# Outputs of a chunked delta-rule attention formed once per 128 tokens instead of once per 32

## The chip, the cores and the metric

The kernel runs on the 8 cores of one Trainium2 chip. Each core takes two rows of the batch (2 sequences of 512 tokens with 256 channels); the cores share nothing. The metric is device time in microseconds of the slowest core. Lower is better.

## The reference, cut to what matters

Four layers with residuals: an attention with decay, a mixture-of-experts layer (MoE), a delta-rule attention, and the same MoE again. The change is in the delta-rule attention:

```python
q = x @ Wq; k = x @ Wk; k = k / max(norm(k), 1e-12)      # 8 heads of 32
v = silu(x @ Wv); beta = sigmoid(x @ Wb)
def step(S, inp):                                          # one token
    Sk = einsum('bhk,bhkv->bhv', kt, S)
    S  = S + einsum('bh,bhk,bhv->bhkv', bt, kt, vt - Sk)
    ot = einsum('bhk,bhkv->bhv', qt, S)
o = layernorm(all ot) * ln_w + ln_b
```

All of it is in float32. The MoE after it has 16 routed and 2 shared experts, computed for all tokens and weighted.

## The kernel before

The program has two blocks. The second one holds the delta attention of both rows and three passes of MoE work: pass 0 is the first MoE of row 1, passes 1 and 2 are the second MoE of rows 0 and 1. Every engine follows one order written out by hand, `SCHEDULE_2`, in which each name is a step (`key_state.0.5` is that step for row 0, chunk 5) and `+n` stands for n items of expert work. Each engine runs its part of each step in that order and never changes it, so an instruction that waits on a semaphore holds up everything behind it on its engine.

The attention of a row is worked in 4 tiles of 128 tokens (i) and 16 chunks of 32 tokens (g, c = g % 4). It first prepares all tiles (`project`, `turn`, `pairs`), then inverts a 32x32 triangular matrix per chunk and head on VectorE (`invert`, `cross`), then forms each chunk's solved keys and values (`apply`), and then runs the chain over the 16 chunks:
- `key_state`: PE adds the solved keys (`kbT`) times the state `S` into the bank KS (L1596, two matmuls for the two halves of the heads); ScalarE copies 32 rows of KS into `VP` (L1707).
- `query`: PE forms the outputs of 32 tokens in the bank OB: `values` of the chunk before (L1616, 8 matmuls, one per head, stationary 32 columns of `pT`), then queries times the state (L1610, two matmuls with 32 stationary columns).
- `update`: PE adds keys times values to the bank SP (L1626, two matmuls); VectorE masks it to the blocks of the heads and so makes the next `S` (L1820). At c = 3 also the next tile's solved values (L1583, after the update) and the last `values` of the tile; ScalarE then copies OB to the output tile `O` (L1712).

`finish` (five parts) normalises a tile of outputs and adds it to the residual, on VectorE with a square root on POOL (GpSimd).

`pT` comes from `pairs`. There POOL has spread the queries over four heads during `turn` (L1879, two instructions of 128x512 per tile); PE multiplies keys by these in 32x32 blocks of tokens (L1555, `khT`, 8 matmuls of 32 stationary columns, besides 8 with `kbT` for the matrix to invert); VectorE masks the products (L1750).

What lies around the chains: while row 0 is prepared and inverted, PE works on pass 0. After pass 0 the chain of row 0 runs with the preparation of row 1 between its steps and then with `invert.1`; there is no expert work in this stretch (about 424 to 508 us in the profile). Then pass 1 starts, its ranking of experts (L509 to L514, VectorE) is followed by `apply.1` and the chain of row 1, with expert items between the steps (524 to 605 us), and pass 2 ends the kernel. An item of expert work on PE is `g`, `u` (L363) or `d` (L400); `d` waits for POOL's `lo` (L483), a subtraction of 128x512 once per expert.

A float32 matmul of the program stands as two matmul records and two weight loads in the trace, so "x4" at L1610 is two matmuls.

Of the kernel before, what the change touches and what calls it, by code (L numbers as in the profile page):

```python
# [30 lines left out]
           "same16": 128, "same32": 128, "heads4": 4, "causal": DQ, "nhalf": 32}  # L31
# [141 lines left out]
def hybrid_layers(nc, x, maa, maa_w1, maa_w2, decay_w1, decay_w2, time_decay, u_col, w_rkvo, ln_a,  # L173
# [10 lines left out]
    with ctx:  # L184
# [1202 lines left out]
        with ExitStack() as stack:  # L1387
            sem = Sems(stack)

            def t(name, shape, dt=f32):  # L1390
# [10 lines left out]
            KX, QX = (tile_of[i].rearrange("p (a h n) -> p a h n", a=NH, h=4) for i in (1, 3))  # L1401
# [11 lines left out]
            VP, S = t("vp", [P, 4, C]), t("d_s", [P, NH, P])  # L1413

            KH, KHT, KBT, QT, PT = ([t(f"{n}{row}", shape) for row in range(ROWS)] for n, shape in (
                ("kh", [P, NT, C]), ("khT", [P, NH, T]), ("kbT", [P, NH, T]), ("qT", [P, NH, T]), ("pT", [P, NT, DH, DQ])))

            UT, O = KHT, N
            ostats, omv, ove = (t(n, [P, NT, k]) for n, k in (("ost", 6), ("omv", 2), ("ove", 2)))

            d_chain, vp_zero = sem("dve_chain"), sem("values_cleared")
            ld_delta, ld_eye, stored = sem("delta_loaded"), sem("eye_loaded"), sem("outputs_stored")
            D = [sem.group(f"d{row}", "zero kx xt vb kb vbb ov orr kc qk sq ss rn kh pt turn exp a st0 st1 mat inv tst mul "
# [24 lines left out]
            def ring_of(step):  # L1448
# [11 lines left out]
                                 PT[0][0:E, :, :, :].rearrange("p t h q -> p (t h q)")[:, 0:T], (banks[5], banks[7]))})  # L1460

            with nc.Block() as block:
# [45 lines left out]
                def _(pe):  # L1508
# [37 lines left out]
                    def pairs(row, i):  # L1546
                        pe.wait_ge(D[row]["turn"], 3 * i + 3)
                        pe.wait_ge(D[row]["kx"], 4 * i + 4)
                        pe.wait_ge(D[row]["exp"], i + 1)
                        b = early(row).take(pe, ("ap", row, i))  # L1550
                        for at, left, right in ((0, KBT[row], KX), (C, KHT[row], QX)):
                            for a in range(NH):
                                for c in range(4):
                                    rows, toks = slice(32 * c, 32 * c + 32), slice(i * P + 32 * c, i * P + 32 * c + 32)
                                    last = pe.matmul(b[rows, at + a * P:at + a * P + P], left[:, a, toks], right[:, a, :, rows],  # L1555
                                                     start=True, stop=True)
                        last.then_inc(early(row).filled, 1)
# [20 lines left out]
                    def solved_values(row, i):  # L1578
# [3 lines left out]
                        for a in range(NH):  # L1582
                            pe.matmul(KS[:, a * P:a * P + P], UT[row][:, a, i * P:i * P + P], ident[:, :],  # L1583
                                      start=a == 0, stop=False)

                    def key_state(row, g):
# [8 lines left out]
                        for a in range(NH):  # L1595
                            last = pe.matmul(KS[rows, a * P:a * P + P], KBT[row][:, a, toks], S[:, a, :],  # L1596
# [3 lines left out]
                    def outputs(g):  # L1600
                        return OB[32 * (g % 4):32 * (g % 4) + 32, 0:C]

                    def query(row, g):
                        i, c = g // 4, g % 4
                        if c > 0:
                            values(row, g - 1)
                        elif i > 0:
                            pe.wait_ge(D[row]["os"], i)
                        for a in range(NH):
                            pe.matmul(outputs(g)[:, a * P:a * P + P], QT[row][:, a, g * 32:g * 32 + 32], S[:, a, :],  # L1610
                                      start=a == 0, stop=False)

                    def values(row, g):
                        i, c = g // 4, g % 4
                        for h in range(DH):
                            last = pe.matmul(outputs(g)[:, 32 * h:32 * h + 32], PT[row][:, i, h, :],  # L1616
                                             VP[:, c, 32 * h:32 * h + 32], start=False, stop=h == DH - 1)
                        if c == 3:
                            last.then_inc(D[row]["o"], 1)
# [361 lines left out]
```

## Time and profile before

| | |
|---|---|
| time, median of 3 runs | 716.77 us (715.99 to 729.68) |
| the profiled execution's own time | 713.31 us |
| span of its slowest core (core 6) | 711.5 us |
| spans of the 8 cores | 701.1 to 711.5 us |
| mean granted clock of the two dies | 0.918 and 0.922 |
| PE busy | 618.3 us (87%) |
| VectorE (DVE) busy | 461.2 us (65%) |
| ScalarE (ACT) busy | 232.6 us (33%) |
| GpSimd (POOL) busy | 229.6 us (32%) |

Busy time counts instructions in flight; matmul records overlap, so what a matmul costs is read from the start of one to the start of the next. PEclk is the granted clock of TensorE as a share of full speed: 1.00 is 2.4 GHz, 0.50 is 1.2 GHz.

### The profile page before, as it was taken

How to read it: one execution, taken by the hardware profiler on the slowest of the kernel's cores; microseconds unless marked ns; L12 is line 12 of the kernel's file. 1: busy time of each engine (PE TensorE's matmuls, PEld its weight loads, DVE VectorE, ACT ScalarE, POOL GpSimd, SP SyncE). 2: the span in 40 equal slices, each digit the busy share in tenths (PEclk: the TensorE clock that was granted, in tenths of full speed). 3: DMA queues.
4: the chain of work that ended last, by engine and by line, in shares of the span. 5: the costliest groups of instructions: out<-in, count | busy, mean ns of one | idle time of the engine just before them, and what ended most of it. 6: DMA issues, size and time to landing. Idle time of an engine off the chain costs nothing. (4 is left out here: it accounts for less than half of the span.)

```text
span 711.5 us, 11652 instructions; the slowest of 8 cores (701.1 to 711.5 us)
## 1 busy us (share of the span) xinstructions
PE 618.3 (87%) x4579; PEld 389.3 (55%) x4593; DVE 461.2 (65%) x906; ACT 232.6 (33%) x463; POOL 229.6 (32%) x202
## 2 busy tenths in 40 slices
PE   5799868889899999977899979875788999979996
PEld 2486334655455665554565556653465666645564
DVE  3644887877788887766379963579753554773333
ACT  1232614243433323335432325510222223323332
POOL 1013586814614210028542325520001312322322
PEclk9955988896999999999999999995599999999999
DMA  8700004000011002020332120110212111003210
GB/s 213 231 0 0 1 1 133 2 1 0 1 62 31 30 31 75 16 89 9 92 101 56 45 60 5 22 37 0 59 16 86 37 36 49 23 29 112 69 60 29
DMA packets 35784, 34.71 MB, mean 49 GB/s; under 512 B 19601, under 2 KB 25810, under 8 KB 35218
## 3 DMA queue, kind: packets, MB, share of 16 engines
q1 hardware_dynamic: 35730, 33.98, 16.6%
q8 instruction: 36, 0.59, 0.4%
q14 instruction: 18, 0.15, 0.1%
HBM read 30.69 MB, written 3.28 MB: 48 GB/s over the span
## 5 line engine op out<-in xcount | busy, mean ns | idle before, releaser
L483 POOL TENSOR_TENSOR fb_hp<-fb_h,fb_hp 128x512 f16<-128x512 f32 x54 | 65.0, 1203 | 162.5 <-ACT fb_hp L472 162.5
L400 PE MATMUL bank<-WD,fb_hp 128*128 128x256 f16 x648 | 81.0, 273 | 7.5 <-POOL fb_hp L483 7.1
L570 DVE TENSOR_TENSOR fb_th<-fb_th,fb_spread 128x512 f32<-128x512 f32 x48 | 35.9, 749 | 70.8 <-ACT fb_th L464 56.1
L400 PEld LDWEIGHTS bank<-WD,fb_hp 128*128 128x128 f16 x648 | 61.8, 98 | 29.4 <-POOL fb_hp L483 13.5
L472 ACT CAST fb_hp<-fb_h 128x512 f16<-128x512 f32 x54 | 33.4, 618 | 94.5 <-DVE fb_h L579 94.3
L363 PE MATMUL bank<-fb_xt,WU 128*128 128x512 f16 x216 | 56.7, 396 | 2.2 <-DVE fb_h L579 2.2
L363 PE MATMUL bank<-fb_xt,WG 128*128 128x512 f16 x216 | 56.0, 394 | 0.5 <-DVE fb_xt L500 0.5
L464 ACT ACTIVATE fb_th<-bank,FS 128x512 f32<-128x512 f32 x54 | 37.1, 687 | 52.0 <-PE bank L363 51.8
L281 POOL TENSOR_TENSOR ve<-ve,consts 128x1 f32<-128x1 f32 (+1 forms) x20 | 16.4, 819 | 102.7 <-DVE ve L276 102.7
L579 DVE SCALAR_TENSOR_TENSOR fb_h<-bank,FU,fb_th 128x512 f32<-128x512 f32 x54 | 40.5, 750 | 11.7 <-PE bank L363 8.4
L363 PEld LDWEIGHTS bank<-fb_xt,WU 128*128 128x128 f16 x216 | 21.1, 102 | 28.2 <-issue 4.2
L363 PEld LDWEIGHTS bank<-fb_xt,WG 128*128 128x128 f16 x216 | 21.7, 101 | 19.5 <-issue 3.8
L400 PE MATMUL bank<-WD,gate_down 128*128 128x256 f16 x216 | 27.4, 273 | 3.3 <-DVE gate_down L483 3.3
L1820 DVE TENSOR_TENSOR d_s<-bank,consts 128x256 f32<-128x256 f32 x30 | 12.7, 423 | 27.1 <-PE bank L1626 26.6
L363 PE MATMUL bank<-gate_down,WG 128*128 128x512 f16 x108 | 27.7, 393 | 2.9 <-DVE gate_down L558 2.9
L1596 PE MATMUL bank<-d_s,kbT 128*32 128x128 f32 x128 | 21.9, 298 | 8.4 <-DVE d_s L1820 8.4
L363 PE MATMUL bank<-gate_down,WU 128*128 128x512 f16 x108 | 27.0, 383 | 0.0
L363 PE MATMUL bank<-qT,WU 128*128 128x512 f16 x108 | 26.4, 379 | 0.6 <-DVE fb_h L579 0.5
L400 PEld LDWEIGHTS bank<-WD,gate_down 128*128 128x128 f16 x216 | 20.5, 98 | 10.7 <-DVE gate_down L483 5.0
L363 PE MATMUL bank<-qT,WG 128*128 128x512 f16 x108 | 26.2, 379 | 0.0
L1707 ACT COPY vp<-bank 32x256 f32<-32x256 f32 x32 | 11.6, 362 | 43.1 <-PE bank L1596 42.8
L472 ACT CAST gate_down<-gate_down 128x512 f16<-128x512 f32 x18 | 11.1, 618 | 40.8 <-DVE gate_down L579 40.6
(321 smaller groups left out, 1317.9 us busy)
## 6 DMA issues: line engine op xcount, KB each, us to landing
fb_spread<-fb_weights SPq DMA_DIRECT2D x48, 256.0 KB, 3.3
up<-fa_weights SPq DMA_DIRECT2D x12, 256.0 KB, 3.2
gate_down<-in_gate SPq DMA_DIRECT2D x1, 2304.0 KB, 13.1
up<-in_up SPq DMA_DIRECT2D x1, 2304.0 KB, 20.0
gate_down<-in_down SPq DMA_DIRECT2D x1, 2304.0 KB, 11.5
X<-in_x SPq DMA_DIRECT2D x2, 512.0 KB, 13.9
WR<-in_w_rkvo SPq DMA_DIRECT2D x1, 1024.0 KB, 7.1
gate_down<-fa_weights SPq DMA_DIRECT2D x4, 256.0 KB, 3.3
```

What stands on the lines that cost most here:

```text
L281: pool.tensor_tensor(ve[row][:, a:b, 1], ve[row][:, a:b, 0], K32["nhalf"][:, 0:b - a], ALU.pow)\
L363: last = pe.matmul(bank[:, :], w[:, pw, a, e * EH:e * EH + EH], self.xt[k][:, px, a, :], start=a == 0 and n == 0, stop=a == NH - 1 and n == 2)
L400: last = pe.matmul((YA, YB)[t // 2][:, (t % 2) * C:(t % 2) * C + C], self.hp[:, e % 2, ph, t * P:t * P + P], WD[:, pw, e, :], start=e == 0 ...
L464: act.activation(self.th[:, :], GB[:, :], ACT.Silu, scale=FS[:, e:e + 1]).then_inc(self.s["tanh"], 1)
L472: act.copy(self.hp[:, e % 2, 0, :], self.h[:, :]).then_inc(self.s["hi"], 1)
L483: eng.tensor_tensor(self.hp[:, e % 2, 1, :], self.h[:, :], self.hp[:, e % 2, 0, :], ALU.subtract)\
L570: dve.tensor_tensor(th, th, self.spread[r % SLOTS], ALU.mult).then_inc(self.s["wd"], 1)
L579: dve.scalar_tensor_tensor(self.h[:, :], UBK[:, :], self.up_factor[:, e:e + 1], th, ALU.mult, ALU.mult).then_inc(self.s["h"], 1)
L1596: last = pe.matmul(KS[rows, a * P:a * P + P], KBT[row][:, a, toks], S[:, a, :], start=False, stop=a == NH - 1)
L1707: act.copy(VP[rows, c, :], KS[rows, 0:C]).then_inc(D[row]["vs"], 1)
L1820: dve.tensor_tensor(S[:, :, :], SP[:, 0:C].rearrange("p (a n) -> p a n", a=NH), K32["same32"][:, :].unsqueeze(1).to_broadcast([P, NH, P]), ...
```

## The change

For each tile, the products of keys and queries are no longer formed in 32x32 blocks during `pairs`. In the chain, `query` at c = 0 and c = 1 forms them for the whole 128 tokens of the tile and four heads each: one matmul with 128 stationary and 512 moving columns into OB, which VectorE masks to `PT` with a causal mask of 128x128 (two instructions of 128x512 per tile). `query` at c = 2 does nothing. At c = 3 PE multiplies the tile's queries by the state at the tile's first token, which is now kept in its own half of `S`, and `update` at c = 3 adds all values of the tile in 8 matmuls with 128 stationary and 32 moving columns. `VP` holds a tile's chunks one under the other, so `update` multiplies only 32 rows of keys and values. POOL spreads the queries in `apply` (tile 0) and in `query` at c = 1 (the next tile) instead of in `turn`; it waits for the products of the tile before. `SCHEDULE_2` is unchanged. VectorE's `pairs` is gone; ScalarE frees the bank instead.

```diff
 def pairs(row, i):                                   # PE
-    pe.wait_ge(D[row]["exp"], i + 1)
-    for at, left, right in ((0, KBT[row], KX), (C, KHT[row], QX)):
-        for a in range(NH):
-            for c in range(4):
-                last = pe.matmul(b[rows, at + a * P:at + a * P + P], left[:, a, toks], right[:, a, :, rows], ...)
+    for a in range(NH):
+        for c in range(4):
+            last = pe.matmul(b[rows, a * P:a * P + P], KBT[row][:, a, toks], KX[:, a, :, rows], ...)

 def query(row, g):                                   # PE
-    if c > 0:
-        values(row, g - 1)
-    elif i > 0:
-        pe.wait_ge(D[row]["os"], i)
-    for a in range(NH):
-        pe.matmul(outputs(g)[:, a * P:a * P + P], QT[row][:, a, g * 32:g * 32 + 32], S[:, a, :], ...)
+    if c < NH:
+        if c == 0 and i > 0:
+            pe.wait_ge(D[row]["os"], i)
+        elif c == 1:
+            pe.wait_ge(D[row]["pt"], NH * i + 1)
+        pe.wait_ge(D[row]["qx"], NH * i + c + 1)
+        pe.matmul(OB[:, :], KHT[row][:, c, toks], QX[:, c, :, :], start=True, stop=True).then_inc(D[row]["ptf"], 1)
+    elif c == 3:
+        pe.wait_ge(D[row]["pt"], NH * i + NH)
+        for a in range(NH):
+            pe.matmul(OB[:, a * P:a * P + P], QT[row][:, a, toks], S[:, 0, a, :], start=a == 0, stop=False)

-def values(row, g):                                  # PE, 8 matmuls per chunk
-    last = pe.matmul(outputs(g)[:, 32 * h:32 * h + 32], PT[row][:, i, h, :], VP[:, c, 32 * h:32 * h + 32], ...)
+def values(row, i):                                  # PE, 8 matmuls per tile
+    last = pe.matmul(OB[:, DN * h:DN * h + DN], PT[:, i % 2, h, :], VP[:, i % 2, DN * h:DN * h + DN], ...)

 def update(row, g):                                  # PE
-    last = pe.matmul(SP[...], KH[row][:, i, a * P:a * P + P], VP[:, c, a * P:a * P + P], ...)
+    last = pe.matmul(SP[...], KH[row][rows, i, a * P:a * P + P], VP[rows, i % 2, a * P:a * P + P],
+                     tile_position=(32 * c, 0), ...)

-def pairs(row, i):                                   # VectorE
-    dve.tensor_tensor(PT[row][:, i, :, :], b[:, C:2 * C]..., K32["causal"]..., ALU.mult)
+def query(row, g):                                   # VectorE
+    if c < NH:
+        dve.wait_ge(D[row]["ptf"], NH * i + c + 1)
+        dve.tensor_tensor(PT[:, i % 2, 4 * c:4 * c + 4, :], OB[:, :]..., K32["causal"]..., ALU.mult)

-def turn(row, i):                                    # POOL
-    pool.tensor_tensor(QX[:, a, :, :], ..., ALU.mult)    # twice
+def spread_query(row, i):                            # POOL
+    for a in range(NH):
+        if i > 0:
+            pool.wait_ge(D[row]["ptf"], NH * (i - 1) + a + 1)
+        pool.tensor_tensor(QX[:, a, :, :], ..., ALU.mult).then_inc(D[row]["qx"], 1)
+def apply(row, n):                                   # POOL
+    if n == 0:
+        pool.wait_ge(D[row]["turn"], 3 * NT)
+        if row == 1:
+            pool.wait_ge(D[0]["ptf"], NH * NT)
+        spread_query(row, 0)
+def query(row, g):                                   # POOL
+    if g % 4 == 1 and g < DG - 4:
+        spread_query(row, g // 4 + 1)
```

## Rows read from the trace of the kernel before

**Rows 1.** Busy time by stretch: stretch, length, each engine (instructions), PEclk, DMA share, GB/s
```profile
350.00:418.00 68.00, 63.61 (x414) 37.38 (x415) 53.24 (x110) 20.58 (x34) 24.12 (x21) 1.00 0.32 89
454.00:467.60 13.60, 11.40 (x188) 8.74 (x188) 8.15 (x21) 4.89 (x14) 4.07 (x6) 1.00 0.13 22
467.60:478.20 10.60, 6.67 (x107) 5.25 (x108) 9.86 (x52) 1.46 (x4) 3.92 (x5) 1.00 0.17 51
478.20:500.00 21.80, 10.53 (x108) 8.17 (x105) 19.75 (x55) 1.82 (x5) 2.16 (x4) 0.53 0.00 0
500.00:508.00 8.00, 5.52 (x25) 5.10 (x26) 7.83 (x10) 2.29 (x5) 0.00 (x0) 0.50 0.01 2
524.00:605.00 81.00, 77.77 (x715) 50.48 (x716) 34.87 (x78) 21.14 (x42) 15.11 (x16) 0.98 0.17 49
```

**Rows 2.** Groups of instructions: busy, mean ns of one, idle before and its releaser
```profile
L1879 POOL TENSOR_TENSOR solved<-qT,consts 128x512 f32<-128x512 f32 x16 | 17.9, 1142 | 3.7 <-ACT qT L1667 3.7
L1199 DVE TENSOR_TENSOR ew<-ew,bank 128x512 f32<-128x512 f32 x16 | 11.0, 685 | 3.6 <-PE bank L853 2.3 <-DVE ew L1199 1.3
```

**Rows 3.** Timeline of PE, first sequence: start, length, instructions, idle before
```profile
462.64 0.30 PE L1596 MATMUL bank<-d_s,kbT 128*32 128x128 f32 x1 [0.95 <-DVE d_s L1820]
463.72 0.71 PE L1626 MATMUL bank<-vp,kh 128*128 128x128 f32 x4
...
464.81 0.60 PE L1616 MATMUL bank<-vp,pT 128*32 128x32 f32 x13
465.22 0.30 PE L1596 MATMUL bank<-d_s,kbT 128*32 128x128 f32 x1
...
465.96 0.62 PE L1610 MATMUL bank<-d_s,qT 128*32 128x128 f32 x4
466.52 0.71 PE L1626 MATMUL bank<-vp,kh 128*128 128x128 f32 x4
```

**Rows 4.** Timeline of PE where expert work parts key_state from query
```profile
556.98 0.60 PE L1616 MATMUL bank<-vp,pT 128*32 128x32 f32 x13
...
557.94 0.82 PE L363 MATMUL bank<-fb_xt,WG 128*128 128x512 f16 x3
```

**Rows 5.** Timeline of PE: the key-query half of a pairs step
```profile
447.54 0.65 PE L1555 MATMUL bank<-solved,khT 128*32 128x128 f32 x16
448.02 0.27 PE L1596 MATMUL bank<-d_s,kbT 128*32 128x128 f32 x1
```

**Rows 6.** Timeline of PE: the nearest 512-column float32 matmuls
```profile
444.12 1.95 PE L1525 MATMUL bank<-WKV,solved 128*128 128x512 f32 x4 [0.33 <-DVEq L1754]
445.91 1.05 PE L1529 MATMUL bank<-WQB,solved 128*128 128x264 f32 x4
```

**Rows 7.** One line's instructions (min/median/max ns, first and last start), then PE timeline
```profile
L356 PE MATMUL bank<-WRT,gate_down x16: 254/262/263, 183.2 to 184.8; 128*128 128x16 f32 x16
...
503.91 3.56 PE L356 MATMUL bank<-WRT,fb_x 128*128 128x16 f32 x16 [1.76 <-ACT fb_x L441]
```

**Rows 8.** Timelines of POOL and VectorE where they meet, and one alone
```profile
332.24 3.47 POOL L1879 TENSOR_TENSOR solved<-qT,consts 128x512 f32<-128x512 f32 x2
...
333.39 1.42 DVE L512 TENSOR_TENSOR fb_x<-fb_x,consts 128x1024 bf16<-128x1024 bf16 x1
...
456.66 1.19 DVE L1836 TENSOR_TENSOR N<-N,LNB 128x256 f32<-128x256 f32 x1
457.97 0.42 DVE L1820 TENSOR_TENSOR d_s<-bank,consts 128x256 f32<-128x256 f32 x1
...
520.26 0.69 DVE L512 TENSOR_TENSOR fb_x<-fb_x,consts 128x1024 bf16<-128x1024 bf16 x1
```

**Rows 9.** Timeline of PE in the first expert layer's start
```profile
339.03 0.30 PE L1537 MATMUL bank<-consts,q 128*128 128x128 f32 x1 [1.99 <-DVEq L1740]
```

**Rows 10.** Timelines of PE and VectorE at the last tile of row 0
```profile
490.27 1.06 PE L1616 MATMUL bank<-vp,pT 128*32 128x32 f32 x16
...
492.00 0.42 DVE L1829 BATCH_NORM_STATS2 ost<-N 128x6 f32<-128x256 f32 x1
```

More of the change, by code:

```diff
@@ L1615, in values @@
+                    def values(row, i):
                         for h in range(DH):
[L1616 to L1619, printed above, removed]
+                            last = pe.matmul(OB[:, DN * h:DN * h + DN], PT[:, i % 2, h, :], VP[:, i % 2, DN * h:DN * h + DN],
+                                             start=False, stop=h == DH - 1)
+                        last.then_inc(D[row]["o"], 1)
@@ L1625, in update @@
                             for a in range(NH):
-                                last = pe.matmul(SP[:, a * P:a * P + P], KH[row][:, i, a * P:a * P + P],
-                                                 VP[:, c, a * P:a * P + P], start=g == 0 and a == 0,
-                                                 stop=True, skip_group_check=True)
+                                last = pe.matmul(SP[:, a * P:a * P + P], KH[row][rows, i, a * P:a * P + P],
+                                                 VP[rows, i % 2, a * P:a * P + P], start=g == 0 and a == 0,
+                                                 stop=True, skip_group_check=True, tile_position=(32 * c, 0))
                             last.then_inc(D[row]["up"], 1)
@@ L1632, in update @@
                         if c == 3:
-                            values(row, g)
+                            values(row, i)
                     stages = dict(project_in=project_in, project=project, turn=turn, pairs=pairs, apply=apply,
@@ L1690, in pairs @@
                         act.copy(AS[:, i % 2, :], b[:, 0:C]).then_inc(D[row]["a"], 1)
+                        act.wait_ge(D[row]["a"], i + 1)
+                        act.sem_inc(early(row).empty(("ap", row, i)), 1)
                     def apply(row, n):
@@ L1703, in key_state @@
                         rows = slice(32 * c, 32 * c + 32)
-                        if g == 0:
-                            act.wait_ge(vp_zero, 1)
                         act.wait_ge(D[row]["ks"], g + 1)
-                        act.copy(VP[rows, c, :], KS[rows, 0:C]).then_inc(D[row]["vs"], 1)
+                        act.copy(VP[rows, (g // 4) % 2, :], KS[rows, 0:C]).then_inc(D[row]["vs"], 1)
                     def update(row, g):
@@ L1843, in finish @@
                             norms.standardise(dve, row, (i, i + 1), ("y", row, i))
-                    stages = dict(norm_x2=norm_x2, project=project, pairs=pairs, invert=invert, cross=cross, apply=apply, update=update,
+                    stages = dict(norm_x2=norm_x2, project=project, invert=invert, cross=cross, apply=apply, query=query, update=update,
                                   finish=finish)
@@ L1896, in finish @@
                             norms.root(pool, row, (i, i + 1), ("y", row, i))
-                    pool.memset(VP[:, :, :], 0.0).then_inc(vp_zero, 1)
-                    stages = dict(norm_x2=norm_x2, project_in=project_in, project=project, turn=turn, invert=invert, finish=finish)
+                    stages = dict(norm_x2=norm_x2, project_in=project_in, project=project, invert=invert, apply=apply, query=query, finish=finish)
                     follow(ORDER_2, ffn.on_gpsimd(pool), stages)
```

68 lines of the change are left out of this document (30 added, 38 removed).

## The prediction

> **What bounds the kernel now.** I first read the busy time of each engine by stretch, because the change touches three stretches and each has another bound [rows 1]. From 350 to 418 us (pass 0) PE is busy 63.6 of 68 us: PE bounds. From 454 to 467.6 us (chain of row 0 beside the preparation of row 1) PE has 11.4 of 13.6 us and VectorE 8.2: PE and the latency of the chain share the bound. From 467.6 to 508 us VectorE is busy 37.4 of 40.4 us with `invert.1` and `cross.1`, while PE is half idle and from 478 us its clock is at 1.2 GHz: VectorE bounds, and each instruction added to it lengthens the stretch. From 524 to 605 us (chain of row 1 between expert items) PE is busy 77.8 of 81 us: PE bounds. Pass 2 isn't touched. The chain of work that ended last names the same engines in the same order: PE, then VectorE's inversion, then PE.
>
> The second view is PE's timeline, start to start. It shows something the durations hide: matmuls that write different groups of 32 columns of the array run at once. In row 0, `key_state`, `values` (8 matmuls) and `query` together take 463.72 - 462.64 = 1.08 us [rows 3]: `values` lies wholly beside `key_state`. Parted by expert work, `values` and `query` take 557.94 - 556.98 = 0.96 us [rows 4].
>
> **The matmuls of a tile, before and after.** Before: `query` at c = 0 takes 0.56 us (466.52 - 465.96), the last `values` 0.41 us (465.22 - 464.81) [rows 3]. At c = 1 to 3 `values` and `query` take 0.96 us where the order parts them from `key_state`, else 1.08 - 0.56 = 0.52 us. In row 1 the order parts 7 of the 12. Row 1: 4 x 0.56 + 7 x 0.96 + 5 x 0.52 + 4 x 0.41 = 13.2 us.
> After: eight products with 512 moving columns. The nearest are those of L1525: 445.91 - 444.12 = 1.79 us for two, 0.895 each [rows 6]. Queries times the state now have 128 stationary columns like the updates: about 0.56 us per tile. `values` has 128 stationary and 32 moving columns. The nearest row is the router, L356, with 128 stationary and 16 moving: 16 records start within 1.6 us, 0.107 us each at full clock, and take 3.56 us at half clock [rows 7]. So its cost is that of its weight loads: 16 x 0.107 = 1.71 us per tile. The lower bound is today's 0.41. I take 1.71, because in L356 the stationary tile is the same and only the moving one is shorter. Row 1: 8 x 0.895 + 4 x 0.56 + 4 x 1.71 = 16.2 us. So PE gains nothing in the chain: +3.0 us in row 1 (bounds -2.2 and +4), though there are 96 matmuls fewer in `values` per row: they were small, and they ran side by side. The update with 32 instead of 128 rows has the same moving and stationary columns; I cost it at nothing (0 to -0.1 us each).
>
> **VectorE.** Added are 16 masks of 128x512 with one operand from a bank. The same shape is L1199: 0.685 us each [rows 2]. Removed are 8 masks of half the size, like L1820's 0.42 us [rows 8].
>
> **POOL.** The spread costs 1.14 us in the mean [rows 2], two per tile, as often as before. It moves from `turn` to `apply` and `query`. What matters is what it meets: at 332 us two spreads take 3.47 us, and the ranking's L512 beside them 1.42 us instead of 0.69 alone (L513 behind it likewise) [rows 8]. At 456 us, beside another spread, L1836 takes 1.19 us, while L1820, of the same size but with an operand in a bank, takes 0.42 right behind it. So a meeting costs VectorE up to 1.45 us, and the new masks should not feel it. (The Trainium skill, "SBUF — State Buffer", section "SBUF: two separate sides", says that VectorE instructions with two SBUF inputs and POOL instructions take one pair of ports as an exclusive lock, and the other blocks for the whole instruction. The rows agree in kind; by the rule a meeting with two spreads would cost 2.3 us instead of 1.45, and the sum below would be 0.8 us larger.)
>
> **Stretch by stretch.**
> *Pass 0, preparation of row 0.* `turn.0.2` waits 1.99 us on PE until VectorE frees a bank [rows 9]; ahead of that VectorE has the stretched ranking (2 x 0.73 = 1.45 us) and a mask of 0.42. Both go: -1.9 us, and what is late next is `turn.0.2` itself, some 0.1 us behind. The key-query halves of `pairs` (448.02 - 447.54 = 0.48 us each [rows 5]) go too, but behind them the experts wait for the spread of weights by DMA, which moves with the 1.9 us alone. POOL's wait ahead of `pairs` goes, covered by the same wait for VectorE. Sum **-1.9** (0 to -4).
> *Row 0, 424 to 508 us.* Up to 467 us: products at c = 0 and 1 cost 0.895 instead of 0.56 and 0.52; the first two stand in a run bound by PE: +0.6 us. POOL's first spread meets VectorE's normalisation of row 1's input, which `project_in.1` waits for: +0.5 (0 to 1.5). Between 440 and 454 us PE saves `query` at c = 2 (0.5) and three halves of `pairs` (1.4); the burst of `values` (+1.3 per tile) and the wait for OB's copy behind it at the end of tile 1 take that back. So `invert.1` starts about +1.1 us later. From there VectorE is the bound: the masks of tile 3 cost 2 x 0.69 = 1.4 us (those of tile 2 lie ahead of it, in the 1.1). Then two waits: at half clock the product of chunk 13 takes about 1.8 us against 1.1 for what it replaces, and VectorE stands waiting for it; and `values` of tile 3 takes 3.56 us instead of 1.06, after which ScalarE copies OB and `finish.0.3.0`, today started at 492.00 without a wait [rows 10], must wait: up to 2.4 us. Behind it on VectorE stands all of `cross.1`, and pass 1 behind that. If the clock stays high here, both nearly go; today it falls behind a stretch in which PE was busy 6.7 of 10.6 us [rows 1], and the new burst fills part of that. I take half, 1.2 (0 to 3). Sum **+3.7** (0 to +7).
> *Row 1, 508 to 605 us.* POOL's first spread comes right behind pass 1's second `lo`, beside the ranking of experts, on which the router's weights and their DMA depend: +1.4, like the meeting at 332 us (0 to 2.3). PE's matmuls: +3.0, in a stretch where PE idles 3 of 81 us. The masks lie beside PE's work: behind a product come the update (0.56 us) and expert items, at least 0.65 us long in all but the neighbouring chunks of a tile's start, so the state is late by 0.1 to 0.2 us at most once or twice. POOL waits for a product at c = 1 and then spreads for 2.3 us; behind it stands `lo`, for which `d` waits. By the order the next `lo` stands behind the update and two or more expert items at chunks 1 and 9, and only one item behind the update at chunk 5: 0 to 1 us, covered by the `u` item ahead of its `d`. Sum **+4.4** (+1 to +8).
>
> **Sum.** -1.9 + 3.7 + 4.4 = +6.2 us on the profiled execution: 713.3 + 6.2 = 719.5 us. That execution is 3.5 us under the median of the three runs, 716.8 us, so the forecast as a median is 716.8 + 6.2 = **722.9 us**.
>
> **The rivals.**
> *A. The clock holds.* The burst of `values` at the end of tile 2 and the long products keep TensorE at 2.4 GHz past 480 us, and the router of pass 1 too (1.71 instead of 3.56 us [rows 7]). For: PE gets some 30% more work there. Against: after its last `values` PE has nothing to do until pass 1, in either kernel [rows 10]. It takes off 1.2 + 1.85, and if POOL also misses the ranking 1.4: +1.7, or 718.5 us.
> *B. The weight loads hide.* `values` costs 0.41 us per tile as today: -5.2 in row 1, -1.2 at tile 3 of row 0, -1 ahead of it. -1.2 us in all: 715.6 us. For: `values` today loads 8 x 2 tiles of weights within 0.41 us. Against: L356, with 128 columns.
> *C. VectorE and POOL set the pace of row 1 (slower).* PE's `key_state` waits for a state that stands behind a mask on VectorE, which itself waits for a product on PE. It decides from the point where the expert items after an update last less than what VectorE has queued ahead of L1820. Price: 8 x 0.69 = 5.5 us in row 1, the full 3 instead of 1.2 us in row 0, and the three late `lo` of 1 us: 6.2 + 5.5 + 1.8 + 3 = +16.5, or 733 us; with half of the masks 730. For: a waiting VectorE holds up all that stands behind it in the order. Against: it is busy 35 of 81 us there [rows 1].
>
> **Chances.** Forecast 0.62 (its own range 719 to 728), A 0.17, B 0.08, C 0.13. The range to hold 8 in 10 reaches from B's upper side to C's lower: 716 to 731. A measurement of this kernel can tell a difference of about 2%, 14.3 us. Faster by more needs savings that no row shows: 0.03. Slower by more is most of C: 0.11. Within 2%: 0.86.
>
> **What would show it.** Right: `values` at 1.7 us per tile in PE's timeline, 3.5 at half clock; products 0.9 us apart; masks of 0.69 us; VectorE idle ahead of `finish.0.3.0`; L512 at 1.4 us at the ranking of pass 1 and at 0.69 at that of pass 0; pass 2 as long as before. Wrong: `values` well under 1.7 (B); PEclk at 1.0 from 480 to 500 us (A); PE idle for L1820 or L483 in row 1 (C).

## The result

The four runs of the changed kernel give 742.17, 745.45, 761.02 and 807.59 us, median 753.24; the kernel before, on the same chip, gives 717.38 (715.99 to 729.68). In the two highest the cores of a die ran at a lower clock than the others, so the comparison uses the other two: **1.0375 times the time before, interval 1.0311 to 1.0439**. The change makes the kernel 3.75% slower. The forecast was 722.9 us (716 to 731), with a chance of 0.11 for slower by over 2%; the kernel came out slower than the whole range.

The profiled execution takes 742.17 us, its slowest core (core 1) 740.4 us; before it was 713.31 and 711.5 us. To see where the 28.9 us lie I cut each core's trace, from the chain's start (the first solved values, L1583 before, L1582 after) on, at four events: the last copy of the matrices to invert (ScalarE), the end of the inversion (VectorE's last L1800 before, L1801 after), the last `values` of row 1, and the last output (L586). Each is taken at the instruction's start. "Row 0" below is the second stretch: the chain of row 0's later tiles with `invert.1` and `cross.1`. "Row 1" is the third: `apply.1` and the chain of row 1 with pass 1. Medians of the 8 cores, us:

| kernel | chain start to last copy | row 0 | row 1 | pass 2 |
|---|---|---|---|---|
| before | 34.5 | 46.5 | 93.1 | 103.5 |
| changed | 35.5 | **64.5** | **102.0** | 104.3 |

Row 0 is 18 us longer and row 1 8.9; the other two stretches add 1.8. What lies between the router of pass 0 and the chain's start is unchanged: 115.3 and 115.4 us.

**Stretch by stretch.** The windows of [rows 1], now on core 1 of the changed kernel, with the later ones laid where the work now is (columns as there):

```profile
350.00:418.00 68.00, 62.84 (x390) 35.73 (x388) 52.59 (x108) 21.18 (x36) 23.04 (x20) 1.00 0.29 84
454.00:467.60 13.60, 11.21 (x87) 7.14 (x86) 7.35 (x16) 5.42 (x16) 3.25 (x5) 0.89 0.11 19
467.60:478.20 10.60, 10.60 (x38) 8.02 (x38) 1.86 (x5) 1.10 (x3) 1.17 (x2) 0.50 0.18 53
478.20:500.00 21.80, 19.28 (x66) 12.62 (x65) 14.71 (x70) 1.83 (x5) 6.10 (x8) 0.50 0.00 0
500.00:532.00 32.00, 19.23 (x71) 13.82 (x70) 27.03 (x57) 3.75 (x9) 1.62 (x3) 0.50 0.01 6
548.00:638.00 90.00, 89.55 (x518) 54.10 (x518) 43.31 (x89) 22.49 (x44) 23.06 (x24) 0.95 0.16 45
```

From 467.6 to 478.2 us VectorE was busy 9.86 of 10.6 us before; now it is busy 1.86 us and PE all 10.6, at 1.2 GHz. VectorE's work hasn't gone: it waits for PE. The bound has moved to PE, and PE runs at half clock.

The order puts several steps of the chain ahead of `invert.1` on VectorE, so a slow chain also delays the start of the inversion. Its first instruction, on core 6 before and on core 1 of the changed kernel (the last matrix is copied at 461.1 and 465.1 us there):

```profile
470.30 0.23 DVE L1769 TENSOR_TENSOR q<-inverses,problems 128x1 f32<-128x1 f32 x2
```

```profile
483.75 0.22 DVE L1770 TENSOR_TENSOR q<-inverses,problems 128x1 f32<-128x1 f32 x2
```

In the medians of the 8 cores it starts 9.1 us behind the last copy before and 18.6 now, and from there to the end of the inversion it takes 37.5 and 45.9 us. So 9.5 of the 18 us lie ahead of the inversion and 8.4 in it.

**How the clock fell.** PE's timeline, core 1 (start, length, what, idle before):

```profile
453.75 1.87 PE L1618 MATMUL bank<-vp,pT 128*128 128x32 f32 x16
455.55 0.62 PE L1595 MATMUL bank<-d_s,kbT 128*32 128x128 f32 x4
...
459.65 1.02 PE L1609 MATMUL bank<-qx,khT 128*128 128x512 f32 x2
460.60 0.71 PE L1628 MATMUL bank<-vp,kh 32*128 32x128 f32 x4
463.19 0.62 PE L1595 MATMUL bank<-d_s,kbT 128*32 128x128 f32 x4 [1.88 <-DVE d_s L1821]
...
464.98 1.22 PE L1628 MATMUL bank<-vp,kh 32*128 32x128 f32 x4
...
471.03 3.46 PE L1618 MATMUL bank<-vp,pT 128*128 128x32 f32 x16
474.42 1.06 PE L1595 MATMUL bank<-d_s,kbT 128*32 128x128 f32 x4
475.41 2.08 PE L1609 MATMUL bank<-qx,khT 128*128 128x512 f32 x2
477.42 1.22 PE L1628 MATMUL bank<-vp,kh 32*128 32x128 f32 x4
479.15 1.06 PE L1595 MATMUL bank<-d_s,kbT 128*32 128x128 f32 x4 [0.52 <-DVE d_s L1821]
480.14 2.08 PE L1609 MATMUL bank<-qx,khT 128*128 128x512 f32 x2
```

After an idle time of 1.88 us the same update goes from 0.71 to 1.22 us in the record: the clock has fallen by 465 us, at the last copied matrix. Before it fell at about 478 us [rows 1], some 17 us behind that copy. At half clock a chunk with a product (c = 0 or 1) takes 480.14 - 475.41 = 4.73 us, one thing after the other: product 2.01, update 1.15 and the wait for the state's mask, `key_state` 0.99. And the clock does not come back on this core: PEclk is 0.50 in every window from 467.6 to 532 us, though PE is busy 19.28 of the 21.8 us from 478.2. The cores differ: on five the records of the update are long (over 0.4 us) from the last copy on, on two from 10 us behind it, and on core 4 from 19 us behind it. Their row 0 takes 64.5, 62.6 and 59.5 us, in that order.

The idle time that came first was made by VectorE, beside POOL's moved spreads. POOL's timeline, the spread in row 0 and the first of row 1:

```profile
459.66 2.13 POOL L1879 TENSOR_TENSOR qx<-qT,consts 128x512 f32<-128x512 f32 x2
...
539.92 3.47 POOL L1879 TENSOR_TENSOR qx<-qT,consts 128x512 f32<-128x512 f32 x2
```

These rows of VectorE answer to the L1836 row of [rows 8]:

```profile
459.80 1.05 DVE L1836 TENSOR_SCALAR N<-N,omv,ove 128x256 f32<-128x256 f32 x1 [0.74 <-POOL ove L1904]
460.89 1.19 DVE L1837 TENSOR_TENSOR N<-N,LNB 128x256 f32<-128x256 f32 x1
462.11 0.69 DVE L1753 TENSOR_TENSOR pT<-bank,consts 128x512 f32<-128x512 f32 x1
462.72 0.41 DVE L1821 TENSOR_TENSOR d_s<-bank,consts 128x256 f32<-128x256 f32 x1
...
474.93 0.43 DVE L1830 BATCH_NORM_STATS2 ost<-N 128x6 f32<-128x256 f32 x1 [4.39 <-ACT N L1714]
...
477.52 0.69 DVE L1753 TENSOR_TENSOR pT<-bank,consts 128x512 f32<-128x512 f32 x1 [1.76 <-PE bank L1609]
478.67 0.42 DVE L1821 TENSOR_TENSOR d_s<-bank,consts 128x256 f32<-128x256 f32 x1 [0.46 <-PE bank L1628]
...
513.80 0.43 DVE L1830 BATCH_NORM_STATS2 ost<-N 128x6 f32<-128x256 f32 x1 [2.39 <-ACT N L1714]
```

PE's 1.88 us of waiting end with the state's mask (462.72), which stands behind the two lengthened instructions and a mask of products. The masks of products take the 0.69 us of [rows 2]. The wait ahead of `finish.0.3.0`, which started without one before [rows 10], is 2.39 us, as the prediction's upper value (2.4); not foreseen are the same wait for tile 1 (4.39 us), and the waits ahead of each mask (1.76 us here), which come with each product at half clock.

**Row 1.** PE's timeline in the chain of row 1, core 1, to hold against [rows 4] and [rows 7]:

```profile
557.67 1.02 PE L1609 MATMUL bank<-qx,khT 128*128 128x512 f32 x2
558.62 0.71 PE L1628 MATMUL bank<-vp,kh 32*128 32x128 f32 x4
559.26 1.49 PE L400 MATMUL bank<-WD,fb_hp 128*128 128x256 f16 x12
...
569.43 1.87 PE L1618 MATMUL bank<-vp,pT 128*128 128x32 f32 x16
571.23 0.62 PE L1595 MATMUL bank<-d_s,kbT 128*32 128x128 f32 x4
```

Read start to start: product 0.95 (0.895 by [rows 6]), update 0.64 (before 559.04 - 558.60 = 0.44 between expert items), `values` 571.23 - 569.43 = 1.80. The ranking beside POOL's second row above, to hold against [rows 8]:

```profile
541.07 1.42 DVE L512 TENSOR_TENSOR fb_x<-fb_x,consts 128x1024 bf16<-128x1024 bf16 x1
542.52 1.42 DVE L513 TENSOR_TENSOR fb_x<-fb_x 128x1024 bf16<-128x1024 bf16 x1
```

Where row 1 lengthens is seen at ScalarE's 16 copies of KS into `VP`, one per chunk. Medians of the 8 cores, us (the parts' medians need not add up to the stretch's):

| kernel | end of inversion to first copy | first to third | third to last | to last values |
|---|---|---|---|---|
| before | 18.6 | 10.1 (9.4 to 11.8) | 62.8 | 1.8 |
| changed | 20.4 | 12.1 (10.9 to 13.8) | 67.0 | 2.4 |

So +1.8 ahead of the chain, where the ranking is, +2.0 at its start, +4.2 in the steady part, which is 62.8 and 67.0 on nearly every core, and +0.6 at the end.

**Pass 0.** The wait ahead of `turn.0.2`, 1.99 us before [rows 9], has not gone but grown. The first line is from before (core 6): there PE also waited for POOL's spread ahead of `pairs`. The second is from the changed kernel (core 1), where that wait is gone:

```profile
335.96 0.64 PE L1555 MATMUL bank<-solved,kbT 128*32 128x128 f32 x16 [1.84 <-POOL solved L1879]
```

```profile
340.76 0.30 PE L1538 MATMUL bank<-consts,q 128*128 128x128 f32 x1 [3.60 <-DVEq L1742]
```

The two waits of before, 1.84 + 1.99 = 3.83 us, have become one of 3.60. VectorE's ranking still meets POOL, now with its other work: L512 takes 0.99 us and L513 1.53 us (at 336.45, beside L483), and POOL's L1867 1.53 us at 332.79, against 0.61 us for the latter when alone (342.22).

### The profile page after: what moved, and what is told of

It is laid out like the page before. It is cut to its first block and busy times, and to the rows that moved or that the text cites. A ratio compares the mean times of both kernels' runs of the same rounds, so it can differ in the third digit from the quotient of the medians.

```text
span 740.4 us, 10512 instructions; the slowest of 8 cores (728.5 to 740.4 us)
## 1 busy us (share of the span) xinstructions
PE 649.3 (88%) x4017; PEld 399.2 (54%) x4017; DVE 472.7 (64%) x914; ACT 232.4 (31%) x463; POOL 230.3 (31%) x201
## 5 line engine op out<-in xcount | busy, mean ns | idle before, releaser
L483 POOL TENSOR_TENSOR fb_hp<-fb_h,fb_hp 128x512 f16<-128x512 f32 x54 | 64.9, 1203 | 149.1 <-ACT fb_hp L472 149.1
L579 DVE SCALAR_TENSOR_TENSOR fb_h<-bank,FU,fb_th 128x512 f32<-128x512 f32 x54 | 40.5, 750 | 10.1 <-PE bank L363 6.7
L363 PEld LDWEIGHTS bank<-fb_xt,WU 128*128 128x128 f16 x216 | 20.4, 101 | 26.7 <-issue 3.8
L1628 PEld LDWEIGHTS bank<-vp,kh 32*128 32x128 f32 x120 | 19.6, 229 | 20.2 <-issue 12.3
L1595 PE MATMUL bank<-d_s,kbT 128*32 128x128 f32 x128 | 24.6, 326 | 5.8 <-DVE d_s L1821 5.8
L1628 PE MATMUL bank<-vp,kh 32*128 32x128 f32 x120 | 26.3, 349 | 1.4 <-ACT vp L1709 1.4
L1879 POOL TENSOR_TENSOR qx<-qT,consts 128x512 f32<-128x512 f32 x16 | 18.0, 1134 | 30.1 <-PE bank L1609 30.1
```

The costliest lines, as they stand in the source:

```text
L363: last = pe.matmul(bank[:, :], w[:, pw, a, e * EH:e * EH + EH], self.xt[k][:, px, a, :], start=a == 0 and n == 0, stop=a == NH - 1 and n == 2)
L483: eng.tensor_tensor(self.hp[:, e % 2, 1, :], self.h[:, :], self.hp[:, e % 2, 0, :], ALU.subtract)\
L579: dve.scalar_tensor_tensor(self.h[:, :], UBK[:, :], self.up_factor[:, e:e + 1], th, ALU.mult, ALU.mult).then_inc(self.s["h"], 1)
L1628: last = pe.matmul(SP[:, a * P:a * P + P], KH[row][rows, i, a * P:a * P + P], VP[rows, i % 2, a * P:a * P + P], start=g == 0 and a == 0, s ...
L1879: pool.tensor_tensor(QX[:, a, :, :], QT[row][:, a, i * P:i * P + P].unsqueeze(1).to_broadcast([P, 4, P]), K32["heads4"][:, :].unsqueeze(2) ...
```

## The experiments

Eleven, in the order of what they settle. All times are beside runs of the kernel before on the same chip (medians 716.45 to 717.25 us). The stretches, medians of the 8 cores, us:

| run | time, us | against before | to last copy | row 0 | row 1 | pass 2 |
|---|---|---|---|---|---|---|
| e1: changed + zeros, 128 rows | 734.23 | 1.0228 [1.0185, 1.0271] | 36.0 | 50.7 | 102.8 | 105.0 |
| e9: changed + zeros, 32 rows | 751.03, 751.66 | | 36.1 | 68.6 | 103.7 | 104.2 |
| e2: before + zeros | 718.24 | 1.0014 [0.9989, 1.0039] | 35.4 | 47.0 | 94.1 | 104.8 |
| e3: before, updates of 32 rows | 723.87 | 1.0106 [1.0070, 1.0142] | 35.5 | 46.8 | 97.8 | 103.4 |
| e5: changed, updates of 128 rows | 726.91 | 1.0144 [1.0095, 1.0192] | 34.8 | 51.5 | 98.3 | 103.8 |
| e11: the same in row 0 alone | 733.01 | 1.0231 [1.0186, 1.0275] | 34.2 | 51.3 | 103.8 | 104.8 |
| e10: changed, values of 32 tokens | 726.51 | 1.0124 [1.0069, 1.0180] | 36.2 | 48.7 | 97.2 | 104.8 |
| e4: changed, state ahead of mask | 751.01 | 1.0444 [1.0376, 1.0513] | 35.9 | 64.3 | 103.9 | 104.2 |
| e6: changed, spreads moved | 744.93 | 1.0393 [1.0351, 1.0435] | 34.6 | 60.2 | 101.5 | 104.3 |
| e7: e1 + e4 + e5 + e6 | 722.97 | 1.0084 [1.0058, 1.0110] | 32.9 | 51.9 | 96.4 | 104.7 |
| e8: before, more zeros | 718.78 | 1.0012 [0.9973, 1.0050] | 35.1 | 47.1 | 94.0 | 104.2 |

### Is it the clock? Zeros in the changed kernel

```diff
 def key_state(row, g):                               # PE
+    if row == 0 and g >= 6:
+        for _ in range(4):
+            pe.matmul(YA[:, :], ZEROS[:, 0:P], ZEROS[:, :], start=True, stop=True)
     pe.wait_ge(D[row]["s"], g + 1)
```

> The changed kernel with four matmuls of 128x512 zeros in bf16 ahead of PE's wait for the state, in row 0 from chunk 6 on. Theory 1, the clock: the 18 us that row 0 lost between its last products for the inversion and the end of the inversion come mostly from TensorE's clock, which falls some 15 us earlier than before and leaves PE as the bound at 1.2 GHz. Then PEclk stays at 1.0 up to about 500 us in this run, that stretch falls from 64.5 to about 52 us, and the time is about 730 us. Theory 2, the work: the stretch is longer by what was added to the chain (masks, the burst of values, the waits for both), and the clock only follows. Then the stretch stays above 60 us and the time above 738 us.

Measured: 734.23 us, row 0 at 50.7 instead of 64.5. Work that computes nothing, added to the engine that bounds the stretch, takes 13.8 us off it. The low clock is the larger part of row 0's 18 us; 4.2 us stay with the clock held. Against the kernel before with the same zeros (e2, below) it is 3.7 us in row 0 and 0.6 in the stretch ahead of it, 4.3 together, where I had 3.7 - 1.2 = 2.5 for all but the two waits.

### Is it idle time or what PE does? The same zeros with 32 rows

```diff
+            pe.matmul(YA[:, :], ZEROS[0:32, 0:P], ZEROS[0:32, :], start=True, stop=True, tile_position=(0, 0))
```

> The changed kernel with the same four matmuls of zeros ahead of each of PE's waits for the state in the chain of row 0 from chunk 6 on as in the run with zeros of 128 rows, but the zeros are 32 rows deep (512 columns as before). It asks what it was in the 32-row updates that went with the low clock. Theory 1 (what counts is that PE has work in flight, not how many rows of the array are in use): as with 128 rows, the granted clock stays at 1.00 to about 500 us, the stretch of row 0 from the last copied matrix to the end of the inversion is about 51 us instead of 64.5, and the time is about 734. Theory 2 (the rows in use count): the clock falls to 0.5 at 456 to 476 us as in the changed kernel and stays there, the stretch is 64 to 67 us, and the time is 742 to 746.

Measured: five runs of 751.03 to 786.18 us, the two lowest alike at 751.03 and 751.66; row 0 at 68.6 us (65.4 to 70.6 among the cores), a little over the 64 to 67 of the second theory. The windows of core 1, first with 32 rows, then with 128 (columns as above):

```profile
460.00:480.00 20.00, 20.00 (x67) 11.16 (x64) 5.14 (x13) 1.47 (x4) 2.42 (x3) 0.53 0.13 33
480.00:500.00 20.00, 18.64 (x77) 11.36 (x76) 14.18 (x69) 1.83 (x5) 4.85 (x7) 0.66 0.00 1
```

```profile
460.00:480.00 20.00, 18.64 (x115) 10.58 (x114) 12.39 (x44) 4.04 (x12) 6.81 (x10) 1.00 0.14 37
480.00:500.00 20.00, 17.07 (x101) 10.82 (x100) 19.16 (x67) 2.56 (x7) 2.79 (x4) 1.00 0.00 1
```

From 460 to 480 us PE has records in flight for all of the 20 us in one and 18.64 in the other, and it is the first that runs at 1.2 GHz for nearly all of the time. The two kernels differ in the rows of the zeros alone. So the first theory fails: work in flight did not hold the clock. The second is right in the main, but the clock does not stay down throughout: on this core it comes back for some microseconds twice, hence the 0.53 and 0.66. That PE is busy 19.28 of 21.8 us in the changed kernel and yet stays at 1.2 GHz is of the same kind; which of its matmuls are behind it, the next runs ask. (The Trainium skill, "TensorE: Matmul & The Clock Gate", section "What's actually happening", says that the clock gate is set by how busy the engine has been recently. If busy is taken as time in flight, as a profile shows it, this pair of runs disagrees.)

### Which of the changed matmuls? Updates of 128 rows again

The copies of KS go to `VP` as before (for `values`) and also to `VP4`, in which a chunk's other 96 rows stay zero (for `update`):

```diff
 def update(row, g):                                  # PE
-    pe.matmul(SP[...], KH[row][rows, i, ...], VP[rows, i % 2, ...], tile_position=(32 * c, 0), ...)
+    pe.matmul(SP[...], KH[row][:, i, ...], VP4[:, c, ...], ...)
 def key_state(row, g):                               # ScalarE
+    act.copy(VP4[rows, c, :], KS[rows, 0:C]).then_inc(D[row]["vs"], 1)
```

> The changed kernel with the one part undone that cost 7 us alone in the kernel before: the updates multiply all 128 rows again, from a second copy of the values with zeros around them (ScalarE copies twice, 0.36 us more per chunk behind the copy that the chain waits for; the masked products have one buffer instead of two, for space). If the cost of the 32-row updates adds up with the rest, row 1's stretch (end of the inversion to its last values) falls from 102 to 97.5 us, that of row 0 (last matrix copied to end of the inversion) from 64.5 to 60 to 63 us, and the time to 735 us. If the fall of the clock came from the 32-row updates, that stretch falls to about 51 us and the time to 723 us. If the update's cost was something of the kernel before only, nothing moves.

Measured: 726.91 us; row 0 51.5 (13 us less), row 1 98.3 (3.7 less). The same for row 0 alone:

> The changed kernel with updates of 128 rows (rows of other chunks hold zeros) in row 0 alone; row 1 keeps updates of 32 rows. ScalarE makes both copies in both rows, as in the run with 128 rows in both. Theory 1 (the 32-row update costs in two ways: by its own length where PE bounds, and by the clock in row 0): the row 0 stretch is 51 to 52 us instead of 64.5, as in the run with 128 rows in both, and the row 1 stretch is about 102, as in the changed kernel; the time is about 731. Theory 2 (the length of row 1's stretch follows the clock that row 0 leaves behind): both stretches are as with 128 rows in both (51.5 and 98.3) and the time is about 727.

Measured: 733.01 us; row 0 51.3, row 1 103.8. Row 1 from the third copy to the last: 63.6 us with 128 rows in both, 67.0 with 128 rows in row 0 alone, 67.0 in the changed kernel. The two effects are apart, as the first theory said: in row 0 it is the clock, in row 1's steady part the update's own length, 3.4 us. (Row 1 is 1.8 us longer than in the changed kernel; that lies at the chain's start, 13.8 us from first to third copy, where the cores of the changed kernel range from 10.9 to 13.8.) On core 1 of the run with 128 rows in both the clock still falls at times but comes back:

```profile
460.00:480.00 20.00, 16.30 (x106) 11.47 (x98) 11.20 (x28) 6.62 (x20) 5.41 (x7) 0.83 0.16 41
480.00:500.00 20.00, 13.50 (x72) 9.99 (x72) 18.97 (x84) 3.53 (x11) 5.53 (x8) 0.84 0.00 1
```

### The 32-row update on its own, in the kernel before

```diff
 def update(row, g):                                  # PE
-    pe.matmul(SP[...], KH[row][:, i, a * P:a * P + P], VP[:, c, a * P:a * P + P], ...)
+    pe.matmul(SP[...], KH[row][rows, i, a * P:a * P + P], VP[rows, c, a * P:a * P + P], tile_position=(32 * c, 0), ...)
```

> The kernel before with one part of the change: the updates multiply 32 rows of keys and values instead of 128. The prediction costed that at nothing. The trace of the changed kernel shows 0.64 us from the start of an update to the next matmul where before it was 0.55. If that is the update's own cost, it shows alone too: 30 x 0.09 = 2.7 us more on PE, of which row 1's half counts in full, so 718.5 to 720.5 us. If it comes from what stands around it in the changed kernel, the time stays at 717 us and the distance at 0.55 us.

Measured: 1.0106 times before. Row 1 is 4.7 us longer, row 0 0.3. From the third copy to the last it is 65.2 us on every core instead of 62.8 (64.1 on one core of before): 2.4 us is the update's own length. The other part lies from first to third copy, 12.8 instead of 10.1 us, and is the clock. Core 0 of before and of this kernel, 12 and 8 us from the first copy on:

```profile
521.00:533.00 12.00, 11.95 (x115) 7.41 (x115) 4.40 (x7) 3.47 (x7) 1.16 (x1) 1.00 0.37 123
```

```profile
531.00:539.00 8.00, 8.00 (x44) 3.66 (x42) 1.48 (x3) 1.99 (x4) 0.00 (x0) 0.57 0.36 117
```

Ahead of both PE had stood idle for 3.17 us, waiting for VectorE. In one the clock held through the idle time, in the other it fell. That happens by core: one core of this kernel (9.8 us from first to third copy) held it too, and on one of before (11.8 us) it fell. So this part is not the update's doing with certainty.

One chain step between expert items, kernel before (core 6) and then this one (core 4), PE's timeline:

```profile
557.94 0.82 PE L363 MATMUL bank<-fb_xt,WG 128*128 128x512 f16 x3
558.60 0.61 PE L1626 MATMUL bank<-vp,kh 128*128 128x128 f32 x4
559.04 0.81 PE L363 MATMUL bank<-fb_xt,WG 128*128 128x512 f16 x3
```

```profile
562.80 0.82 PE L363 MATMUL bank<-fb_xt,WG 128*128 128x512 f16 x3
563.55 0.71 PE L1627 MATMUL bank<-vp,kh 32*128 32x128 f32 x4
564.19 0.82 PE L363 MATMUL bank<-fb_xt,WG 128*128 128x512 f16 x3
```

The item ahead takes 0.75 instead of 0.66 us and the update 0.64 instead of 0.44: 0.29 us where expert items stand on both sides. Where the update follows the chain's own matmuls it is 0.09 (0.64 against 551.67 - 551.12 = 0.55). Of the 13 updates from the third copy on 4 are of the first kind: 4 x 0.29 + 9 x 0.09 = 2.0, near the 2.4. In the changed kernel 7 of the 15 updates follow a product, and there the larger price holds too: 0.64 us instead of 0.44 with 128 rows (e5), with the product ahead at 1.06 instead of 0.96. That is why the same edit is worth 3.4 us there. The loads of both last alike (median 0.187 us a record with 32 rows, 0.192 with 128); that the one with fewer rows is hidden less behind the matmuls around it is my reading of the spacing. (The Trainium skill, "TensorE: Matmul & The Clock Gate", section "LDWEIGHTS (loading the stationary operand)", says that a load of 32x128 takes the time of one of 128x128. The records agree, and yet the matmul with fewer rows costs more.) Whether the row group or the float32 type makes the load wait, no run here parts.

### The 128 stationary columns of values

```diff
 def values(row, i):                                  # PE
-    pe.matmul(OB[:, DN * h:DN * h + DN], PT[:, i % 2, h, :], VP[:, i % 2, DN * h:DN * h + DN], ...)
+    pe.matmul(OB[0:32, DN * h:DN * h + DN], PT[:, i % 2, h, 0:32], VP[:, i % 2, DN * h:DN * h + DN], ...)
```

> The changed kernel with values formed for the first 32 tokens of each tile alone: the 8 matmuls at a tile's end have 32 stationary columns instead of 128. Three quarters of the second attention's outputs leave out their part from within the tile, so the output is another. It prices the weight loads of 128 columns that the prediction charged at 1.71 us per tile against 0.41. Theory 1 (the loads cost what the router's do): the 8 matmuls of a tile take 0.4 to 0.6 us at full clock instead of 1.7 to 1.8, the row 1 stretch becomes 4 to 5 us shorter than 102.0, the row 0 stretch 1 to 3 us shorter than 64.5 unless the clock changes, and the time is 734 to 738. Theory 2 (they lie beside other work already): both stretches stay within 1 us and the time is 741 to 743.

Measured: 726.51 us. PE's timeline, core 1:

```profile
556.63 0.69 PE L1618 MATMUL bank<-vp,pT 128*32 128x32 f32 x16
557.16 0.60 PE L1595 MATMUL bank<-d_s,kbT 128*32 128x128 f32 x4
```

16 records in 0.53 us instead of 1.80, and row 1 is 4.8 us shorter: 4 x 1.27 = 5.1. From third to last copy, where three bursts lie (3 x 1.27 = 3.8), it is 64.0 instead of 67.0, and 1.4 instead of 2.4 behind the last. That is the first theory. Row 0 is 15.8 us shorter, where both theories said 1 to 3 with the clock unchanged: the clock came back here too (0.91 and 0.77 in the windows from 460 and 480 us on the same core). So neither the 32-row updates nor the bursts of `values` hold the clock down alone: taking away either one gives back 13 to 16 us, and in both runs the clock still falls at times. A burst lasts 474.42 - 471.03 = 3.39 us at half clock. Why it goes with the low clock no run parts: it could be what PE does in it, or only that the chain is longer by it.

### VectorE's order, POOL's places, and both

e4 puts each mask of products behind the mask of the state on VectorE.

```diff
 def update(row, g):                                  # VectorE
     ... d_s ... .then_inc(D[row]["s"], 1)
+    mask_products(row, g)                            # was query(row, g), ahead of it
```

> The changed kernel with VectorE's masks moved behind the masking of the state in the same chunk, so that the state never stands behind a mask. If the masks ahead of the state set the pace (rival C of the prediction), the state comes 0.7 us earlier in up to 16 chunks and the time falls by 4 to 10 us. By theory 1 VectorE waits for PE's update anyway after the mask (0.4 to 0.5 us in the trace at the half clock), so it falls by 0 to 2 us, and by more only where it moves the fall of the clock.

Measured: no gain, 1.0444; row 0 64.3, row 1 103.9 (on cores 4 to 7 alone 64.4 and 104.0). The masks ahead of the state were not the wait that counts; from third to last copy it is 67.5 us, 0.5 more. Rival C falls with it. e6 moves the spreads off the normalisation and off the ranking.

```diff
 def rank_groups(k):                                  # POOL, behind the ranking
+    if k == 1: ... spread_query(1, 0)                # was in apply(1, 0)
 def query(row, g):
-    if g % 4 == 1 and g < DG - 4:
+    if g % 4 == (2 if (row, g) in ((0, 5), (0, 6)) else 1) and g < DG - 4:
```

> The changed kernel with two of POOL's spreads moved away from VectorE's instructions with two SBUF operands: row 1's first one from the ranking of experts into the 4 us ahead of it, and row 0's for tile 2 from chunk 5 to chunk 6. If the meetings are what the rows of before show, L512 and L513 take 0.69 us again and the stretch of row 1 loses 1.4 us of its 102. If the meeting at chunk 5 (normalisation 1.05 and 1.19 us instead of 0.42 each, PE idle 1.9 us, clock falls) is what lets the clock fall early, row 0's stretch falls from 64.5 to 55 us or less; if the clock falls for lack of matmul work in the whole stretch, it stays above 60 us. So 741 us by the second, 730 us by the first.

Measured: 744.93 us. The ranking, VectorE's timeline:

```profile
547.00 0.69 DVE L512 TENSOR_TENSOR fb_x<-fb_x,consts 128x1024 bf16<-128x1024 bf16 x1
547.73 0.69 DVE L513 TENSOR_TENSOR fb_x<-fb_x 128x1024 bf16<-128x1024 bf16 x1
```

From the end of the inversion to the first copy it is 18.4 us instead of 20.4, so the meeting's 1.5 us are real. Row 1 as a whole is only 0.5 us shorter, as three cores take 70.3 instead of 67.0 us from the third copy to the last; what holds them I have not followed. Row 0 is 60.2 us, 55.2 to 64.3 among the cores, between what the two forecasts said: the long records of the update begin 11 to 20 us behind the last copy on six cores, where in the changed kernel they begin at it on five. So the meeting with POOL is one of the things that go with the early fall, not the only one.

e7 has the edits of e1, e4, e5 and e6 in one.

> The changed kernel with all causes found so far taken away: 128-row updates, both spreads moved, masks behind the state, zeros ahead of PE's waits in row 0 from chunk 6 and ahead of pass 1's first transposes and router. If the causes add up, row 0's stretch is 50 us, row 1's 93 + 3 - 3 (clock at its start) = 93 us, and the time 716 to 721 us: the whole loss but the masks and the larger matmuls is explained. If something else is at work, it stays above 726 us.

Measured: 722.97 us, the best form of the change, and still 0.84% over the kernel before. That is outside the 716 to 721 expected and under the 726 that would have meant another cause. Row 1 keeps 3.3 of its 8.9 us and row 0 5.4 of 18.

### The same zeros in the kernel before

> The kernel before with the same zeros at the same places, as a control. There VectorE's inversion bounds the stretch, so by both theories holding the clock gives little: the stretch of 46.5 us shrinks by 0 to 2 us and the time is 715 to 717 us. If it falls by over 4 us, PE was the bound in the kernel before too.

> The kernel before with zeros in row 0 from chunk 8 on, and also 36 of them ahead of pass 1's first transposes and 6 ahead of its router, where PE waits 8.9 and 1.8 us at 1.2 GHz. If the clock then is at 2.4 GHz when pass 1 starts, the transposes, the router and the first 12 expert matmuls take 0.9, 1.7 and 2.6 us instead of 1.9, 3.6 and 5.3 us: 5.6 us, less 0.5 for the zeros in the chain and what VectorE holds up, so 711 to 714 us. If VectorE bounds that start as well, it stays at 716 us.

Measured: 1.0014 and 1.0012, no difference that can be told. The clock was held and bought nothing, net of the time that the zeros themselves take. The window from 480 us with the first, core 0:

```profile
480.00:500.00 20.00, 10.98 (x138) 7.00 (x139) 19.17 (x60) 2.20 (x6) 1.63 (x3) 0.93 0.00 1
```

VectorE, busy 19.17 of 20 us, bounds that stretch, with PE at either clock. A fall of the clock that is free in one kernel costs 13.8 us in the other, where it also comes some 17 us earlier.

## Why the prediction was wrong

**"The update with 32 instead of 128 rows has the same moving and stationary columns; I cost it at nothing"** is the step that failed. It was an edit without a row: I argued from equal columns and took a range that excluded a loss. By its own length it is worth +2.4 (e3) to +3.4 us (e5, e11) in row 1. Worse, it is one of the two things that keep the clock low in row 0 (e5: 13 us). With its length alone the forecast would have been about 726, inside the range; the clock is what took it out.

**Row 0, +3.7 (0 to +7); measured +19.** The forecast counted from 424 us, so the stretch to the last copy (+1.0) belongs to it beside the +18. With the clock held it is +4.3 (e1 against e2) where the terms without the two waits gave 2.5, so these were not far off. The second step that failed is that I took the clock's course as that of before and asked only whether it would last longer ("the new burst fills part of that", and rival A). It fell at the last copy instead of 17 us behind it, and stayed down. At half clock PE needs 4.73 us for a chunk with a product and becomes the bound; I charged the half clock to two waits (1.2 us), not to the whole chain, and it cost 13.8 us (e1). I also had `invert.1` start about 1.1 us later. From the chain's start it is 1.0 + 9.5 = 10.5 us, as the chain steps ahead of it on VectorE wait for PE. The prediction had the pieces: the low clock from 478 us, the product of 1.8 us at half clock, the meeting with the spread. It did not ask how long the chain must be for PE, and not VectorE, to bound this stretch. Rival A had the right subject and the wrong sign.

**Row 1, +4.4 (+1 to +8); measured +8.9.** The ranking's meeting, +1.4, was right: +1.8 ahead of the chain, and gone in e6. PE's matmuls, +3.0, came out at 4.2 + 0.6, of which the 32-row updates are 2.4 to 3.4: the rest, 1.4 to 2.4, is what I had charged 3.0 for. In it `values` at 1.80 us per tile (I said 1.71) and products at 0.95 to 1.06 (0.895) were sized about right, both a little too low; what made the rest smaller all the same I have not traced. Not foreseen is +2.0 at the chain's start. PE has stood idle there for 4.62 us on core 1, against 3.17 on core 0 of before; the 1.45 more is as much as the meeting costs the ranking. After it PE works its first chunk at half clock.

**Pass 0, -1.9; no gain.** From the router to the chain's start it is 115.3 us before and 115.4 now. The wait for VectorE was put down to the spread, but without the spread POOL's next work meets the ranking in its place: L512 and L513 take 2.52 us together, not the 1.38 that I expected (2.84 before). PE's two waits of 3.83 us became one of 3.60. "What is late next" was the right question, answered wrongly.

**Rivals.** B (weight loads hide) is refuted by the 1.80 us and by e10. C (slower, 733 us) had the right sign and the wrong mechanism: VectorE is busy 43.3 of 90 us in row 1 and e4 gains nothing. My rival on the slow side should have been "the clock falls earlier".

**Not settled:** why the 32-row updates and the bursts of `values` go with the low clock, as undoing either is enough to bring most of it back, and whether the first fall at 465 us needs the idle time of 1.88 us. e6, which takes that meeting away, moves the fall back on most cores and wins 4.3 us of row 0 alone.

## What to carry to other kernels

Where a chain on PE runs near the fall of its clock, work out the stretch at both clocks: the length at half clock decides whether the fall is free or sets a new bound. Fewer, larger matmuls were not cheaper where they bring full weight loads for few moving columns, and fewer rows were not cheaper at all here: an edit "with the same columns" needs a row before it is costed at nothing. Zeros that hold the clock are a cheap test of which case one is in.

## What the runs showed of the hardware beyond what I had expected

- Four matmuls of zeros per chunk, 128x512 each, hold the clock at 1.00 from 460 to 500 us; with 32 rows it is 0.53 from 460 to 480 us, with PE in flight 20.00 of 20 us.
- A float32 update of two matmuls with 32 rows in place of 128 costs 0.64 us from start to start instead of 0.44 between f16 items, and 0.09 us more for the item ahead of it.
- After the same idle time of PE (3.17 us) the clock held on one core and fell on another.
- VectorE's 128x256 operations with all operands in SBUF take 1.05 and 1.19 us beside a spread on POOL instead of 0.40 and 0.42 alone (479.02 and 479.45 us); POOL's 128x256 products, beside the ranking, 1.53 instead of 0.61.
